# A four-layer graph network on one core: the last two node windows of layers 2 to 4 in another order

### What is the reference?

```python
h = relu(layernorm(x))                       # before every layer
# layer 2: mean of the neighbours
x = x + h @ W_self + b_self + (segment_sum(h[src], dst) / max(deg, 1)) @ W_neigh
# layer 3: weighted sum
s = 0.95 * segment_sum(h[src] * edge_weight, dst)
x = x + ((h + 2 * s) / 2 + 0.05 * h) @ W + b
# layer 4: messages
m = relu(concat(h[src], h[dst], edge_attr) @ W1.T + b1) @ W2.T + b2
u = relu(segment_sum(m, dst) @ Wu.T + bu)
x = x + layernorm(h + u) * gamma + beta
```

### What does the change do?

At the end of the sweep, window 201 counts as closed with group 402 instead of one step later. The older window's `finish` (and in layer 3 the `products`) is placed around the staging of the last two windows as the diff shows; TensorE multiplies window 200 ahead of the last group's sums in layers 2 and 3. `next_sums` gets a wait on its own previous result.

```diff
         def finished(i, c, lag):
             j, e = before(i, c, lag)
-            if e % 2 == 0:
+            alone = isinstance(j, int) and j * BODY + e == NBR - 1
+            if isinstance(j, int) and j * BODY + e >= NBR or e % 2 == 0 and not alone:
                 return None
...
                     eng.wait_ge(m["T"], k + 1)                     # next_sums, VectorE
+                    if isinstance(k, int) and k:
+                        eng.wait_ge(m["sums"], k)
...
+                        last = l == 1 and isinstance(i, int) and i * BODY + c == NBR   # messages, VectorE
                         if FEW_ and (ks := finished(i, c, 2)):
                             eng.wait_ge(fin[l]["st"], ks[0] + 1)
+                            if last:
+                                finish(l, *ks)
                         if has(i, c, 1):
                             accumulate(l, *before(i, c, 1), mm[l], deg if l == 1 else None, 1)
...
                             stage(l, *ks)
-                        if l == 2 and (ks := finished(i, c, 4)):
+
+                        place = i * BODY + c - NBR if isinstance(i, int) else 0
+                        if l == 2 and place != 2 and (ks := finished(i, c, 3 if place == 1 else 4)):
                             products(*ks)
-                        if ks := finished(i, c, 2):
+                        if (ks := finished(i, c, 2)) and not last:
                             finish(l, *ks)
...
-                    if ks := finished(i, c, 3):                    # layer3, VectorE
+                    ending = isinstance(i, int) and i * BODY + c >= NBR - 1
+                    if (ks := finished(i, c, 3)) and not ending:
                         finish(3, *ks)
-                    if ks := finished(i, c, 1):
+                    if new := finished(i, c, 1):
                         j, e = before(i, c, 1)
                         eng.wait_ge(added[3], after(NW * (j * BODY + e + 1) if has(i, c, 1) else NW * NBR))
-                        stage(3, *ks)
+                        stage(3, *new)
+                    if ks and ending:
+                        finish(3, *ks)
...
+                        early = isinstance(i, int) and i * BODY + c == NBR - 1         # messages, TensorE
+                        if FEW_ and early and (ks := finished(i, c, 1)):
+                            window_sums(l, *ks)
                         if has(i, c, 0):
                             when(gathered[c], 16 * TB * uses(l, c, i), eng, "pe")
                             sums(l, i, c, onehot[l], ring, S, (lambda j: (ones[:, 0:1], S)) if l == 1 else None)
...
-                        if ks := finished(i, c, 1):
+                        if (ks := finished(i, c, 1)) and not early:
                             window_sums(l, *ks)
-                        if ks := finished(i, c, 2):
-                            window_turned(l, *ks)
                         if l == 2:
                             if ks := finished(i, c, 3):
                                 window_products(*ks)
+                        if ks := finished(i, c, 2):
+                            window_turned(l, *ks)
```

### Where does the old version spend its time?

The page is one execution under the profiler, slowest core; times in us unless marked ns, Lnnn a source line. Parts: engine busy times, 40 slices in busy tenths (PEclk is TensorE's granted clock), DMA queues, the critical chain, the costliest instruction groups (busy, mean ns, idle before and its releaser), DMA issues.

```text
span 8323.8 us, 172504 instructions
## 1 busy us (share of the span) xinstructions
PE 6117.9 (73%) x30516; PEld 5020.8 (60%) x30516; DVE 3869.4 (46%) x16230; ACT 1759.6 (21%) x5996; POOL 6146.1 (74%) x6457
## 2 busy tenths in 40 slices
PE   6777777777666666666656666666668999999999
PEld 4666666666555555555544444444447888888887
DVE  7777777777633333333333333333333444444444
ACT  5333333333200000000001110111002222222222
POOL 6777777777377777777767777777776777777776
PEclk7555555555555555555555555555555555555555
DMA  4222222222222222222222222222222232322322
GB/s 116 68 68 68 68 68 68 67 68 67 80 63 64 63 64 63 63 64 63 63 61 70 70 70 70 70 70 70 70 70 72 79 80 79 79 79 79 80 79 70
DMA packets 547599, 592.31 MB, mean 71 GB/s; under 512 B 251539, under 2 KB 428681, under 8 KB 546922
## 3 DMA queue, kind: packets, MB, share of 16 engines
q0 software_dynamic: 206336, 422.99, 19.5%
q1 hardware_dynamic: 243626, 117.11, 5.8%
q10 hardware_dynamic: 96960, 46.41, 2.2%
HBM read 524.46 MB, written 61.32 MB: 70 GB/s over the span
## 4 chain that ended last, share of the span: by engine, by line
POOL 38%; PE 28%; issue 19%; DVE 7%; DMA 3%; DVEq 2%; ACT 1%; SPq 1%; POOLq 1%; ACTq 0%
POOL ring L957 38%; PE bank L1362 28%; DMA ring<-h_table,idx 2%; DVEq L292 1%; DVE U L522 1%; SPq L970 1%; DVE U L521 1%; DMA U<-u_table 0%; DVE U L547 0%; POOLq L274 0%; DVE U L545 0%; DVEq L349 0%; ACT U L1226 0%; DVE U L640 0%; ACT R L1173 0%
## 5 line engine op out<-in xcount | busy, mean ns | idle before, releaser
L957 POOL DMA_INDIRECT ring<-h_table,idx x4836 | 4611.1, 953 | 1633.8 <-issue 1593.5
L1362 PE MATMUL bank<-S,ring 128*128 128x32 f32 x12920 | 3081.8, 403 | 540.3 <-DMA ring<-h_table,idx 414.9
L1362 PEld LDWEIGHTS bank<-S,ring 128*128 128x128 f32 x12920 | 2875.8, 328 | 869.5 <-issue 809.5
L957 POOL DMA_INDIRECT ring<-a_table,idx x1612 | 1533.9, 952 | 514.3 <-issue 509.4
L1282 ACT ACTIVATE U<-U,eps_c 64x1 f32<-64x1 f32 x606 | 178.4, 294 | 3580.3 <-DVE U L787 3559.0
L1362 PE MATMUL bank<-S,CD 64*128 64x128 f32 x3224 | 835.1, 438 | 10.6 <-DMA S<-b_table 10.0
L1362 PE MATMUL bank<-S,ones 128*1 128x32 f32 x3224 | 235.8, 237 | 735.3 <-DMA ring<-h_table,idx 638.0
L1362 PEld LDWEIGHTS bank<-S,CD 64*128 64x128 f32 x3224 | 717.2, 325 | 90.1 <-issue 77.4
L1226 ACT ACTIVATE U<-U 128x139 f32<-128x139 f32 x1624 | 496.2, 307 | 831.1 <-DVE U L522 819.4
L1362 PEld LDWEIGHTS bank<-S,ones 128*1 128x1 f32 x3224 | 174.0, 101 | 778.3 <-issue 778.1
L483 DVE TENSOR_TENSOR S<-iota,dloc 128x128 f32<-128x128 f32 (+1 forms) x1615 | 469.5, 291 | 349.3 <-issue 334.0
(11 more groups left out here) (216 smaller groups left out, 6584.6 us busy)
## 6 DMA issues: line engine op xcount, KB each, us to landing
ring<-h_table,idx POOLq DMA_INDIRECT x4836
CD<-in_ea_rows SPq DMA_DIRECT2D x403, 64.0 KB
ring<-a_table,idx POOLq DMA_INDIRECT x1612
U<-u_table SPq DMA_DIRECT2D x1218, 8.7 KB
xh_table<-U ACTq DMA_DIRECT2D x202, 64.0 KB
U<-xh_table SPq DMA_DIRECT2D x202, 64.0 KB
U<-in_ea_cols SPq DMA_DIRECT2D x58, 154.0 KB
ea_rows<-in_ea_cols SPq DMA_DIRECT2D x58, 154.0 KB
```

The lines of the kernel that those rows point to most:

```text
L957: g.indirect_dma_start(out=ring[:, c, j, :], out_offset=None, in_=tables[l][:, :], in_offset=bass.IndirectOffsetOnAxis(ap=idx[:, p, k:k + ...
L1362: return nc.tensor.matmul(to, l_, r_, start=start, stop=stop)
```

### How long did it take before?

| | |
|---|---|
| median of 3 runs | 8327.11 us (8325.26 to 8328.5) |
| profiled execution, its own time | 8325.92 us |
| span of its instructions | 8323.8 us |
| PE / DVE / ACT / POOL busy | 73% / 46% / 21% / 74% |
| layer 3's first gather | 4223.51 us |
| layer 4's first gather | 6270.06 us |
| last store issued | 8318.42 us |

### What was expected?

Steady loops were taken as paced by the GpSimd gathers and, in layer 4, by TensorE, with a serial tail ending each layer. Tail savings of 2.9 + 1.1 + 1.3 = 5.3 us off 8327.1 gave 8321.8 us, range 8318.0 to 8325.5.

### Faster or slower?

The edit cost 0.76% of the run time.

The changed kernel took 8391.04 us (median of 6 runs, 8388.78 to 8392.5) against 8327.77 us beside it: ratio 1.0076, 95% interval 1.0065 to 1.0086. It is 63 us slower, where 5 us less had been forecast. The profiled execution took 8390.48 us, its span is 8388.3 us.

What follows compares the result with a forecast made beforehand.

Steps and rivals of the forecast that it cites:

- Steady loops keep their order: Steady loops of the layers: the change leaves their order of work alone; no change of their time was counted.
- Layer 2's only gains one wait per window: Layer 2's steady loop: one added wait per window, on a result long there; no cost was counted.
- The three tails: Serial ends of layers 2, 3 and 4, after the last sums: forecast to shrink by 2.9, 1.1 and 1.3 us.
- The stated way to the other side: Layer 4's loop: a shifted start settles it into laps 0.3 us longer, on each of 28; about 8330 us.

Runs made afterwards that it cites:

- 11 against 13: Kernel before, old order, with 11 or 13 idle semaphore increments in VectorE's program between layers 3 and 4: 8365.97 us with 11, 8395.38 us with 13.

### Why was the prediction wrong?

**The main cause.** The change added a wait to `next_sums` that became 12 instructions in the unrolled laps of layer 2, and one more came with the reordering. These 13 moved VectorE's layer-4 loop to a place in the program where each branch back costs more fetch time (the program is itself read in by DMA, block by block): VectorE's two stops behind the branch grew from 2.69 + 0.73 to 3.75 + 2.83 us. A lap took 73.14 us instead of 70.55, 67 us over the 26 laps measured, of some 68 lost. Thirteen idle semaphore increments put ahead of that loop in the otherwise unchanged kernel took it from 8326.9 to 8395.4 us, and 30 in the changed kernel took it from 8391.0 to 8318.8 us.

**"Steady loops keep their order", so nothing changes there: the step that failed.** The prediction put the loops' change of time at nothing because their order of work doesn't change. The order did stay, and layers 2 and 3 kept their laps (69.93 and 69.97, 70.19 and 70.26 us, before and after). But an unchanged loop is not an unchanged cost when the code ahead of it has grown. Before the change VectorE already stood still for 2.66 us behind the branch back of layer 4's loop, for no reason that the profile showed. That row was the warning, and the prediction rests on no row of a loop. With TensorE busy for 99% of layer 4's loop, a longer stop of VectorE had nowhere to hide: TensorE waited 2.09 us for the relu of the messages behind it.

The Trainium skill tells of such a stop under "Instruction fetch mechanics" of "Runtime: NRT & Kernel Launch": the program is streamed ahead in order, and a taken branch to a target outside the two pages held stalls until that page has been fetched. The trace agrees, with 2.59 to 2.99 us of idle VectorE behind each of 26 branches of this 392-instruction loop. The same section has refills of 16 KiB, 256 instructions, and calls a crossing mostly hidden; here the packets that follow VectorE's loop are of 8192 bytes, one per 128 instructions, and a crossing 6 or 8 instructions behind the branch cost 2 us more of standing still. The measurement decides.

**"Layer 2's only gains one wait per window".** Wrong in the reading of the diff: the wait is emitted only where the window's number is a constant, in the unrolled laps. The trace has 12 of them, not some 200, and the page 13 more instructions in all. Those 13 don't cost by waiting, but by standing there: 13 increments that wait for nothing cost as much in the old order.

**The three tails: right in themselves.** The serial stretch at the end of layer 2 was forecast to shrink by 2.9 us and did by 2.6 (17.59 to 15.02 between the gathers), layer 3's by 1.1 and did by 1.3 (23.23 to 21.91), layer 4's by 1.3 and did by about 1.05. There the last store was forecast to lose 0.9 us behind the square root and the store before it; it was issued 1.4 us after its data, where the last store before the change took 0.2. Together 4.9 us, 5.3 forecast. As kernel time they aren't shown clear of noise. With the layer-4 loop moved on by 30 instructions the changed kernel was 8.1 us faster than the kernel before, but its laps of 70.37 instead of 70.55 us account for 4.6 of that, which leaves some 3.5 us to the reordering. With the loop near its old place (all but one of the added waits left out, laps of 70.60 us) it was 0.9 us faster, ratio 0.9999 (0.9989 to 1.0008).

**The stated way to the other side: right in form, wrong in cause and size.** The prediction named a longer lap of layer 4, from the shifted start of its gathers and by 0.3 us, about 8330 us. It came as 2.6 us a lap, by instruction fetch, and the old order with 13 idle instructions shows it as well, with no start shifted by the tails. The range, 8318.0 to 8325.5 us, was drawn around the tails alone and left the loops no way to move.

### What carries over to other kernels?

When a change adds or removes instructions ahead of a loop that is fetched anew in each lap, compare the lap times of every later loop, the idle time behind each branch back, and the instruction packets on the page, before judging the change by what it was meant to do. A change worth a few us was buried here under 68 us of placement, and with the loop in another place looked better than it was. To tell the two apart, put idle instructions ahead of the loop in both kernels: it costs a loop of one line. If a loop's start falls just ahead of a block's boundary or its end just behind one, move it.

### What did the runs show of the hardware?

- VectorE's layer-4 loop of 392 instructions was fetched again in every lap, in packets of 8192 bytes: 5 per lap in the kernel before, 6 in the changed kernel and in the old one with 13 idle instructions ahead of the loop.
- The stop behind the branch back had a mean of 2.69 to 2.75 us over 26 laps where the loop ends inside its fourth block, and of 3.75 and 3.78 us where its last 2 instructions lie in a fifth. In the packet times two transfers then start close together behind the branch (7440.08 and 7440.92 us). That the first is the look-ahead for the block behind the fifth, and holds up the fetch of the loop's start, is read from the order of the packets and not shown by itself.
- With 19 or 104 instructions between the loop's start and the next boundary (the kernel before, and the changed one with 30 idle instructions ahead of the loop) the second stop was 0.73 and 0.74 us; with 8 or 6 it was 2.74 and 2.85. The next block isn't there yet when the first is used up so soon: in the changed kernel its transfer began at 7443.90 us and the seventh instruction of the lap at 7445.81. In the kernel before the transfer began at 7408.32 and the twentieth instruction at 7410.10, after a pause of 0.78 us. With 104 no such pause is left; that is likely why those laps took 70.37 and not 70.55 us, but it is not shown by itself.
- A stop costs only where the lap hangs on it. In layer 2 VectorE's sequencer paused for 3.52 to 3.86 us behind the branches before the change and for 3.25 to 3.59 us after it, and the laps didn't get shorter (69.93 and 69.97 us).
- Two instructions of placement, 11 against 13, were worth 29 us of 8366.
